# Rotary partners by DMA, a mask in rows, one copy in layer 3, a bias on TensorE, and rows by GpSimd in a four-layer decoder

## The diff under test

Five parts. (1) In the three rotary calls the swapped projections go; keys and queries, projected once, are copied by ScalarE into `RK`, and DMAs on SyncE's queue write them to the partner partitions: eight per pair in `L0a` and `L3x`, two in `L2a`. `RK` gets two buffers; the products and sums move one slot (GpSimd) or to the end of the slot (VectorE). (2) In `L1x` the mask is laid as rows in `MQ` by four small DMAs per pair, and eight matmuls over 32 rows replace four over 128. (3) In `L3x` the turned context and the turned rows share one `psF` fill and one copy. (4) In `L0x` the bias is added by a TensorE matmul instead of a GpSimd sum. (5) In layers 1 and 2 the normalised rows are written by two GpSimd operations instead of two VectorE ones.

```diff
-            rows_on_dve = True
+            rows_on_dve = by_rows or tally or ln_o
+            MQ = mem.sb("MQ", [P, 2, 2, SEQ], BF16) if mask is by_key else None
...
-            RK = mem.sb("RK", [P, 2, 512]) if turned else None
+            RK = mem.sb("RK", [P, 2, 2, 2, 2 * P]) if turned else None
+            SWAPS = 0 if not turned else 2 if swap == "halves" else 8
...
+            bias_on_pe = by_rows
+            bias_row = rowx[:, 0, :] if ln_o else None if bias_on_pe else bo
# SyncE
+                    B = T + 1 if turned else K
+                    if B.ok:
...  (the four key DMAs, now for pair B)
+                    if turned and K.ok:
+                        made(sp, "o_k", K.p + 1)
+                        pace(sp, S)
+                        made(sp, "o_q", K.p + 1)
+                        for n in range(SWAPS):
+                            dst, src_ = (slice(64 * n, 64 * n + 64), slice(64 - 64 * n, 128 - 64 * n)) if swap == "halves" else (slice(n, P, 8), slice((n + 4) % 8, P, 8))
+                            sp.dma_start(RK[dst, K.u, 1, :, :], RK[src_, K.u, 0, :, :]).then_inc(parity_sem("stored", K), 16)
+                    if mask is by_key and K.ok:
+                        made(sp, "side_made", 1)
+                        pace(sp, S)
+                        for r in range(4):
+                            sp.dma_start(MQ[32 * r:32 * r + 2, K.u], maskk[0:P:SEQ, bass.ds(K.t, 2), :]).then_inc(parity_sem("w_in", K), 16)
# GpSimd: this block stood near the slot's end, with M = T + 2
+                    M = T + 1
+                    if turned and M.ok:
+                        if not products_on_dve:
+                            parity_wait(g, "stored", M, 16 * SWAPS)
+                            rope_product(nc.gpsimd, M, 0, ck).then_inc(S["gates"].sem, 1)
+                        made(g, "gates", M.p + 1)
+                        parity_wait(g, "keys_in", M - 2, 16 * HQ)
+                        nc.gpsimd.tensor_tensor(KT[:, M.u], RK[:, M.u, 0, 0], RK[:, M.u, 1, 0], ALU.add).then_inc(S["k_roped"].sem, 1)
+                        parity_wait(g, "stored", M, 16 * SWAPS)
+                        rope_product(nc.gpsimd, M, 1, cq).then_inc(S["gates_out"].sem, 1)
+                        made(g, "gates_out", M.p + 1)
+                        made(g, "scores", M.p - 1)
+                        nc.gpsimd.tensor_tensor(QT[:, M.u], RK[:, M.u, 0, 1], RK[:, M.u, 1, 1], ALU.add).then_inc(S["q_roped"].sem, 1)
# TensorE
+                    if mask is by_key:
+                        mk = MQ[:, T.u].unsqueeze(2).to_broadcast([P, 2, HQ, SEQ])
+                        for s in range(2):
+                            for r in range(4):
+                                nc.tensor.matmul(psS[64 * s:64 * s + 64, r].rearrange("p (j b) k -> p j b k", j=2),
+                                                 idb[quarter(r), 32 * r + s:32 * r + s + 1].to_broadcast([32, SEQ]), mk[quarter(r)],
+                                                 start=True, stop=False, skip_group_check=True)
...
-                def fill_projection(N, s_, w, ws, done):
-                    m = nc.tensor.matmul(psF[:, 0:256], w, s_[:, N.u, :], start=True, stop=True)
-                    if ws is not None:
-                        m = nc.tensor.matmul(psF[:, 256:512], ws, s_[:, N.u, :], start=True, stop=True)
-                    m.then_inc(S[done].sem, 1)
+                def fill_projection(N, s_, w, done):
+                    nc.tensor.matmul(psF[:, 0:256], w, s_[:, N.u, :], start=True, stop=True).then_inc(S[done].sem, 1)
...
+                        if bias_on_pe:
+                            nc.tensor.matmul(psJ, ident, bo.unsqueeze(1).to_broadcast([P, 2, D]), start=True, stop=False, skip_group_check=True)
# ScalarE
                         if turn_c:
-                            made(act, "f_tc", N.p + 1)
-                            made(act, "f_v", N.p - 1)
-                            nc.scalar.activation(CT[:, N.u, :], psF[:, 0:256], ACT.Copy).then_inc(S["o_tc"].sem, 1)
+                            nc.scalar.activation(CX[:, N.u].rearrange("p c t -> p (c t)"), psF[:, :], ACT.Copy).then_inc(S["o_tx"].sem, 1)
...
-                            made(act, "k_roped", N.p)
-                            raw_parts(0, (bk, bks)).then_inc(S["o_k"].sem, 1)
+                            made(act, "k_roped", N.p - 1)
+                            pace(act, S)
+                            nc.scalar.activation(RK[:, N.u, 0, 0], psF[:, 0:256], ACT.Identity, bias=bk if bk is not None else zero).then_inc(S["o_k"].sem, 1)
# VectorE: this product stood right after the subtraction (L765); it is now the last but one of the slot
+                    M = T + 2
+                    if turned and products_on_dve and M.ok:
+                        parity_wait(dv, "stored", M, 16 * SWAPS)
+                        rope_product(nc.vector, M, 0, ck).then_inc(S["gates"].sem, 1)
```

More of the change, by code:

```diff
@@ L251, in build, with attention @@
         S.advance(dict(zeroed=1))
-        def attention(L, q, k, v, o, qs=None, ks=None, bq=None, bqs=None, bk=None, bks=None, bo=None,
+        def attention(L, q, k, v, o, bq=None, bk=None, bo=None, swap=None,
                       cq=0, ck=0, cross=False, norm=None, mask=None, ln_o=False, affine=None, keep=None, tally=False, arrive=False, tables=None, follows=None):
@@ L259, in attention @@
             by_rows = tables is not None
-            turned = ks is not None
+            turned = swap is not None
             turn_c = cross and norm is not None and not by_rows
@@ L267, in attention @@
             XR = mem.sb("XR", [P, 2, 2, D])
-            XT = mem.sb("XT", [P, 2, 2 * P])
-            CT = mem.sb("CT", [P, 2, 2 * P]) if turn_c else None
+            CX = mem.sb("CX", [P, 2, 2, 2 * P]) if turn_c else None
+            XT = CX[:, :, 1, :] if turn_c else mem.sb("XT", [P, 2, 2 * P])
+            CT = CX[:, :, 0, :] if turn_c else None
             CR, CV = (mem.sb(n, [P, 2, 2 * P]) for n in ("CR", "CV")) if raw else (None, None)
             RA = mem.sb("RA", [P, 2, 2, 2 * P]) if by_rows else None
-            RK = mem.sb("RK", [P, 2, 512]) if turned else None
+            RK = mem.sb("RK", [P, 2, 2, 2, 2 * P]) if turned else None
+            SWAPS = 0 if not turned else 2 if swap == "halves" else 8
             QK = mem.sb("QK", [P, 2, 2, 2 * P])
@@ L313, in attention @@
             srcv = (CV if raw else CT) if cross else XT
-            bias_row = rowx[:, 0, :] if ln_o else bo
+            bias_on_pe = by_rows
+            bias_row = rowx[:, 0, :] if ln_o else None if bias_on_pe else bo
             def parity_wait(eng, name, K, each):
@@ L375, in slot @@
                         sp.dma_start(CV[:, K.u, :], io["ctxT"][:, bass.ds(K.p * 256, 256)]).then_inc(parity_sem("side_in", K), 16)
-                    if K.ok:
-                        made(sp, "k_roped" if turned else "o_k", K.p + 1)
+                    B = T + 1 if turned else K
+                    if B.ok:
+                        made(sp, "k_roped" if turned else "o_k", B.p + 1)
                         pace(sp, S)
-                        made(sp, "scores", K.p - 1)
+                        made(sp, "scores", B.p - 1)
                         for b in range(HQ):
-                            sp.dma_start(KB[b:P:HQ, K.u, b, :, :].rearrange("p s k -> p (s k)"), KT[b:P:HQ, K.u, :]).then_inc(parity_sem("keys_in", K), 16)
+                            sp.dma_start(KB[b:P:HQ, B.u, b, :, :].rearrange("p s k -> p (s k)"), KT[b:P:HQ, B.u, :]).then_inc(parity_sem("keys_in", B), 16)
+                    if turned and K.ok:
[10 more added lines that the diff above has]
+                            sp.dma_start(MQ[32 * r:32 * r + 2, K.u], maskk[0:P:SEQ, bass.ds(K.t, 2), :]).then_inc(parity_sem("w_in", K), 16)
                     yield
@@ L391, in last, with rope_product @@
                     sp.wait_ge(S["weights_rest"].sem, S["weights_rest"].base + 48)
-            def rope_product(eng, n, tab):
-                parts = RK[:, n].rearrange("p (c s k) -> p c s k", c=2, s=4)
+            def rope_product(eng, M, n, tab):
+                parts = RK[:, M.u, :, n].rearrange("p c (s k) -> p c s k", s=4)
                 return eng.tensor_tensor(parts, parts, rope[:, tab:tab + 2, :].unsqueeze(2).to_broadcast([P, 2, 4, SEQ]), ALU.mult)
@@ L479, in slot @@
                             parity_wait(g, "rows_in", N, 16)
-                            made(g, "f_tc", N.p - 1)
+                            made(g, "f_tx", N.p - 1)
                             pace(g, S)
@@ L492, in slot @@
                             nc.gpsimd.tensor_tensor(keep[0][:, bass.ds(N.t, 2), :], rows_of(N), keep[1].unsqueeze(1).to_broadcast([P, 2, D]), ALU.add)
+                    if mask is by_key and T.i is None and T.c == -4:
+                        nc.gpsimd.memset(MQ[:, :, :, :], 0.0).then_inc(S["side_made"].sem, 1)
                     U = T - 4
@@ L505, in slot @@
```

(50 more changed lines are left out.)

## The computation

```python
def _L0_attn_ref(x, wq, wk, wv, wo):
    ...
    Q = _rope(split_heads(x @ wq.T), THETA)      # partners: features 2i and 2i+1
    K = _rope(split_heads(x @ wk.T), THETA)
    scores = jnp.einsum('bhqd,bhkd->bhqk', Q, K) * scale
    ...
def _L2_attn_ref(hidden_state, Wq, bq, Wk, bk, Wv, bv, Wo, bo):
    q = _rope(hidden_state @ Wq.T + bq)          # partners: features i and i+64
    k = _rope(hidden_state @ Wk.T + bk)
    ...
def _L1_xattn_ref(query, key, value, mask, ...):
    scores = jnp.where(mask[:, None, None, :] == 0, -1e9, scores)   # one mask row per sequence, the same for all queries
    ...
x = _layernorm(x + _L0_attn_ref(x, ...))
x = _layernorm(x + _L0_xattn_ref(x, ctx, ctx, ..., proj_w, proj_b))  # o @ proj_w.T + proj_b
...
x = _layernorm(x + _L3_xattn_ref(x, ctx, ctx, cell, ...))  # layer norms of q, k, v, rope on pairs, mask by cell
```

## Where the time went without the edit

| what | value |
|---|---|
| time, median of 3 runs | 4176.55 us (4169.43 to 4188.85) |
| profiled execution: its own time, its span | 4195.18 us, 4193.4 us |
| granted TensorE clock, mean of the span | 0.919 |
| busy share of the span: PE, DVE, ACT, POOL | 84%, 71%, 55%, 45% |
| `L0a`: first to last start of its 32 score reductions (L762) | 29.8 to 307.9 us |
| `L0x`: the same, 32 | 352.6 to 582.3 us |
| `L1x` and `L1f`: the same, 64 | 1687.0 to 2207.2 us |
| `L2a` and `L2x`: the same, 64 | 2573.2 to 3108.7 us |
| `L3x`: the same, 32 | 3706.3 to 4039.3 us |

### Its profile

One profiled execution on the slowest core, in us unless ns is written; L12 is line 12 of the kernel. 1 busy time (PEld: TensorE's weight loads), 2 busy tenths in 40 slices (PEclk: granted clock), 3 DMA queues, 4 the chain that ended last, 5 costly groups with the idle time before them and its releaser, 6 DMA issues. The chain is left out here.

```text
span 4193.4 us, 127331 instructions
## 1 busy us (share of the span) xinstructions
PE 3542.8 (84%) x46648; PEld 2658.3 (63%) x46648; DVE 2989.2 (71%) x6186; ACT 2297.8 (55%) x3952; POOL 1906.1 (45%) x3001
## 2 busy tenths in 40 slices
PE   8996883688799998999996865999989788879986
PEld 6885763455577776677885653778864345457664
DVE  6886983135599887677884176888877678658875
ACT  5775750234444443677772345777764366556653
POOL 6878956432442111122554433663222255447754
PEclk9997985798899999999995887999989899989998
DMA  2011213467300000111002850001112100000001
GB/s 80 28 56 58 70 46 96 135 193 194 88 17 9 2 0 5 50 44 32 18 17 62 232 156 13 14 14 48 51 40 62 34 1 0 1 25 25 23 10 40
DMA packets 311397, 219.01 MB, mean 52 GB/s; under 512 B 52176, under 2 KB 289744, under 8 KB 310992
## 3 DMA queue, kind: packets, MB, share of 16 engines
q1 hardware_dynamic: 251312, 166.50, 13.6%
q0 software_dynamic: 12288, 25.19, 2.0%
q10 hardware_dynamic: 47520, 23.60, 1.9%
HBM read 131.27 MB, written 54.53 MB: 44 GB/s over the span
## 5 line engine op out<-in xcount | busy, mean ns | idle before, releaser
L1510 DVE TENSOR_TENSOR L0f_G<-L0f_SG,L0f_psH 128x512 f32<-128x512 f32 x106 | 73.0, 689 | 215.9 <-remote 95.2
L762 DVE TENSOR_REDUCE L1x_mx<-L1x_psS 128x32 f32<-128x2048 f32 x64 | 146.7, 2292 | 99.2 <-PE L1x_psS L550 99.2
L762 DVE TENSOR_REDUCE L2a_mx<-L2a_psS 128x32 f32<-128x2048 f32 x64 | 146.7, 2291 | 77.5 <-PE L2a_psS L550 77.5
L2454 POOL TENSOR_TENSOR L1a_rs<-L1a_ag,eps 128x1 f32<-128x1 f32 x64 | 13.0, 203 | 404.0 <-DVE L1a_ag L2619 404.0
L451 POOL TENSOR_TENSOR L1x_rs<-L1x_mv,eps 128x2 f32<-128x2 f32 x64 | 12.5, 195 | 331.6 <-DVE L1x_mv L817 331.6
L1091 POOL DMA_INDIRECT L0f_sorted_x<-X,L0f_IDX x128 | 123.0, 961 | 82.1 <-issue 37.2
L765 DVE TENSOR_TENSOR L2a_PR<-L2a_psS,L2a_mx 128x2048 f32<-128x2048 f32 x64 | 146.7, 2292 | 7.3
L765 DVE TENSOR_TENSOR L1x_PR<-L1x_psS,L1x_mx 128x2048 f32<-128x2048 f32 x64 | 146.7, 2292 | 7.3
L677 ACT ACTIVATE L2a_PT<-L2a_psP 128x512 f32<-128x512 f32 x256 | 146.1, 598 | 2.9 <-PE L2a_psP L599 1.3
L677 ACT ACTIVATE L1x_PT<-L1x_psP 128x512 f32<-128x512 f32 x256 | 145.9, 595 | 1.9
L599 PE MATMUL L2a_psP<-W,L2a_PR 128*128 128x128 f32 x1024 | 145.8, 275 | 0.2
(11 more groups left out here) (627 smaller groups left out, 11702.8 us busy)
## 6 DMA issues: line engine op xcount, KB each, us to landing
L0f_WB<-in_w12a SPq DMA_DIRECT2D x53, 312.0 KB
L0f_XB<-L0f_sorted_x SPq DMA_DIRECT2D x53, 256.0 KB
L0f_sorted_y<-L0f_YB ACTq DMA_DIRECT2D x53, 256.0 KB
L1m_WB<-in_w12b SPq DMA_DIRECT2D x37, 321.0 KB
L1m_XB<-L1m_sorted_x SPq DMA_DIRECT2D x37, 256.0 KB
L1m_sorted_y<-L1m_YB ACTq DMA_DIRECT2D x37, 256.0 KB
L0x_VS<-in_ctx SPq DMA_DIRECT2D x64, 128.0 KB, 2.8
KB<-L1x_QK SPq DMA_DIRECT2D x256, 32.0 KB, 1.8
```

The costliest lines, as they stand in the source:

```text
L762: nc.vector.tensor_reduce(mx[:, T.u, :], sc, AX, ALU.max).then_inc(S["maxed"].sem, 1)
L1510: nc.vector.tensor_tensor(G[0:f, J % 2, c, :], SG[0:f, c, :], up, ALU.mult).then_inc(S["g_ready"].sem, 1)
L2454: nc.gpsimd.tensor_tensor(rs[:, A.par, 0:1], ag[:, A.par, 1:2], eps[:, 0:1], ALU.add).then_inc(S["var_eps"].sem, 1)
```

## Measured

The edit cost 0.9% of the run time.

| what | before | changed |
|---|---|---|
| time, median of 12 runs | 4181.76 us (4160.18 to 4188.85) | 4218.74 us (4184.95 to 4238.92) |
| ratio, 95% interval | | 1.009, 1.0066 to 1.0114 |
| profiled execution: its own time, its span | 4195.18 us, 4193.4 us | 4231.3 us, 4229.5 us |
| granted TensorE clock, mean of the span | 0.919 | 0.909 |

A forecast was written before the change was run, and what follows sets the result against it. The prediction took TensorE as the fullest engine or nearly in every touched stretch, with gains limited by the next engine. Terms of 13, 28, 21 and 20 us sum to 82 us off 4176.6: 4095 us, range 4045 to 4155.

The forecast's parts named there:

- The bound (TensorE is the fullest engine): In every touched stretch TensorE is fullest or nearly, 95.5 to 103.0 of 105 us, so removing its work shortens the stages.
- The first self-attention, forecast 13 us shorter: `L0a`: VectorE's 93.6 of 105 us lets a 9.0 us pair fall only to about 8.0; with the DMA wait, 0.4 us x 32.
- strongest way to slower: Three rotary stages: products wait 1.5 us a pair for swap DMAs behind key copies; 144 us back, near 4240; slower 0.08.
- Layer 3, forecast 21 us shorter: `L3x`: VectorE's 93.6 of 105 us caps 10.7 us a pair near 9.6; with merged turn and copy, 0.65 us x 32.
- Layer 2, forecast 28 us shorter: Layer 2's rotary attention: VectorE also loses the row writes, for which GpSimd has room; 0.9 us x 32.
- GpSimd has room (65.8 of 105): Layer 2: GpSimd, busy 65.8 of 105 us, can take over VectorE's row writes; part of the 28 us.
- Layer 1's mask, forecast 20 us shorter: `L1x`: four full-height mask matmuls cost 1.03 us a pair, eight quarter-height ones about 0.35; 0.65 us x 32.
- Layer 0's cross-attention, forecast unchanged: `L0x`: the bias matmul adds to the stage about what GpSimd saves there; zero.

## Afterwards

### Why the prediction was wrong

The forecast was 4095 us, faster by 2%; measured was 0.9% slower. Main cause: in layer 0's self-attention (`L0a`) the eight DMAs a pair that write keys and queries to their partner partitions take 4.95 us to issue on SyncE's in-order queue, behind four key DMAs of 2.4 us. With the landing, VectorE's product and GpSimd's sum, which releases the next key DMAs, they close a ring, a chain of waits that comes back to its start, of 10.46 us a pair where a pair took 9.0. That stage lost 49.6 us, more than the whole kernel. With two partner DMAs in place of eight, the same bytes, in the first self-attention and in layer 3, these calls took 276 and 286 us in place of 328 and 333, and the kernel ran at 0.984 of the time before; that kernel reads the wrong partners, so it prices the transfers and is no repair. With the old code in the first self-attention alone it ran at 0.996.

- **The bound (TensorE is the fullest engine): right as a reading, not enough.** The work did go: TensorE fell from 103.0 to 84.7 busy us of 105 in the first self-attention. But TensorE was only one limit, and the change put a new one beside it.
- **The first self-attention, forecast 13 us shorter: the step that failed.** It was said that VectorE "now ends its turn with a product that waits for a DMA", and of the 1.0 us a pair that TensorE gave back 0.6 was left for that wait, with no row behind it. It was 2.65 us a pair. The trace before had the price: four key DMAs took 2.38 us to issue, 0.6 us each, so eight more add 4.8 us to the same queue. What was not done is to follow the queue round: key DMAs, swap DMAs, product, sum, key DMAs again. The forecast named this as its strongest way to slower, at 1.5 us a pair in all three rotary calls and a chance of 0.08; the mechanism was the right one, and the first self-attention did lose 1.5 us a pair, the other two did not.
- **With two DMAs the 13 us were not there either.** The stage took 276.2 us, 278.1 before. VectorE still waited 0.6 us a pair for the DMAs, as much as the forecast had left for it, and was busy 95.7 of 105 us; the ring through SyncE, VectorE and GpSimd still closed, at 9.0 to 9.4 us a pair. What the stage would take without that ring is not shown.
- **Layer 3, forecast 21 us shorter, measured 0.** The same ring, 10.57 us a pair against 10.8 to 11.1 before in the steady part, and a slower start, 91.1 us for the first eight pairs against 84.7 at a lower clock, ate the rest; what made the start slower is not shown. With two DMAs the stage was 46.9 us shorter than before, more than twice the forecast. The forecast held VectorE's work fixed at 93.6 of 105 us, which capped the pair near 9.6; with two DMAs the row writes took a mean of 494 ns in place of 871 and a pair took 9.29.
- **Layer 2, forecast 28 us shorter, measured 4.** The failed step is "GpSimd has room (65.8 of 105)". A share of busy time says nothing of order. The two row writes lengthened a ring in which GpSimd's list ends with the bias sum that VectorE's residual waits for, and begins with VectorE's statistics: 9.16 us. With the rows on VectorE again layer 2's two attention calls took 507.6 us in place of 531.5, and 535.5 before: 27.9 us shorter than before. That is the forecast's number, but not by its whole reason: TensorE gave back the 0.9 us a pair that was counted on (an estimate: it was busy 101.3 of 105 us at 9.3 us a pair before, and 102.7 at 8.3), while the row writes did not leave VectorE; they took 340 ns each there in place of 1061, beside a GpSimd that stood idle at that time.
- **Layer 1's mask, forecast 20 us shorter, measured 24.9.** Right, and for the reason given: the mask matmuls fell from 1.03 to 0.42 us a pair, on a TensorE that is busy 101.5 of 105. About 0.2 us a pair more was gained than that; the row writes are not the reason, since with the rows on VectorE the stage was as long.
- **Layer 0's cross-attention, forecast unchanged, measured 10.8 us longer.** VectorE fills it, before and after (102.4 busy of 105), and its row writes grew from a mean of 677 ns to 825, which is 9.5 us over the stage. GpSimd filled it too before (103.8 busy of 105, now 92.7). With the bias back on GpSimd the row writes stayed at 839 ns, so the bias matmul alone is not the cause; with the first self-attention by the old code 7.2 of the 10.8 us remained, so what that call leaves behind is not the main cause. It stays open.

### What to carry to other kernels

Work moved from a busy engine to DMAs is not free when the DMAs share a queue with others: count the issue time of each (here 0.6 us) and follow the queue round until it meets itself, and compare that ring with the time of a pair. Room on an engine by its busy share is not room in its list: ask who waits for the last operation of the list and what the first one waits for. Cut the number of transfers before their size: eight to two, with the same bytes, was worth 51.5 and 46.9 us in two stages, in a kernel that reads other partners than the rotation needs. No run tried the eight DMAs on a second queue. And hold no duration fixed when the order changes: the same short row write took 340 to 1061 ns (below).

### What the runs showed of the hardware

A DMA held SyncE's queue for about 0.6 us at both sizes that were run: 4.95 us for eight of 32 KB, 1.16 us for two of 128 KB. From the end of the issue to the start of the product that waited for the data it was 1.26 us with the eight and 1.75 us with the two.

One short VectorE operation, the row write of 128 by 128 f32 elements from SBUF to SBUF, varied threefold in its mean, from 340 to 1061 ns. In layer 2 of the kernel before, two of them took 2.09 us while GpSimd ran a sum and a product from 2762.35 to 2764.31; in layer 2 with the rows on VectorE two took 0.59 us, and GpSimd stood idle from 2705.87 to 2707.89. The first two rows are of the kernel before, the last two of the one with the rows on VectorE:

```profile
2762.30 2.09 DVE L786 TENSOR_SCALAR X<-L2a_RB,L2a_mv,L2a_rs 128x128 f32 x2
...
2763.04 1.27 POOL L396 TENSOR_TENSOR L2a_RK<-L2a_RK,rope 128x512 f32<-128x512 f32 x1
...
2705.71 0.59 DVE L802 TENSOR_SCALAR X<-L2a_RB,L2a_mv,L2a_rs 128x128 f32 x2
...
2707.89 0.20 POOL L469 TENSOR_TENSOR L2a_rs<-L2a_mv,eps 128x2 f32<-128x2 f32 x1 [2.02 <-DVE L2a_mv L833]
```

The Trainium skill's page "SBUF — State Buffer" says in "SBUF: two separate sides" that VectorE, in an operation of a mode that uses two ports, and GpSimd share a pair of SBUF ports that one of them holds for a whole instruction. These two traces fit that, since the row write is long where GpSimd runs at the same moment and short where it stands idle; which mode it ran in no trace shows. GpSimd's busy share does not tell it: the mean was 1061 ns in layer 2 before, with GpSimd busy 65.8 of 105 us, and 677 ns in layer 0's cross-attention before, with GpSimd busy 103.8, but 825 ns there after, with 92.7.
